# A wait dropped before the eight bursts of scatter DMAs that GpSimd issues inside an attention loop

### What does this kernel compute?

```
x = L0_attn_x                                   # 4 x 1024 x 256, f32
xn = layernorm(x);  x = x + linear_attn(xn) * silu(expert_choice_ffn(xn))
xn = layernorm(x)
s = attention(xn)                               # 16 heads of 64, rotary, causal, 1024 tokens
g = silu(top2_moe(xn))                          # 8 experts, 2 of them for each of 4096 tokens
x = x + s * g
```

### What does the change do?

GpSimd no longer waits for `w_ps` ahead of each of the eight bursts, nor ahead of the counting of the semaphores of the two next stages, which it does once after the eighth burst. The burst now follows the two column writes as soon as the rows loaded earlier are there (`rows_in`). Nothing else moves.

```diff
                             pool.wait_ge(marked, j + 1 + ONE)
                             pool.wait_ge(rows_in[j % 2], 16 * (j // 2 + 1))
-                            pool.wait_ge(w_ps, j * 4 + 1 + ONE)
                             for n in range(TB):
                                 pool.indirect_dma_start(out=d.xd, out_offset=bass.IndirectOffsetOnAxis(ap=d.tok_slot[:, at + n:at + n + 1], axis=0),
                                                         in_=rows[j % 2][:, n * ROW:(n + 1) * ROW], in_offset=None).then_inc(sent, 16)
                         elif j == TOP * B:
-                            pool.wait_ge(w_ps, j * 4 + 1 + ONE)
                             for stage in ("moe", "at2"):
                                 d.signals[stage].count(pool)
```

### What does the profiler show before the change?

The page is one execution under the profiler, slowest core; times in us unless marked ns, Lnnn a source line. Parts: engine busy times, 40 slices in busy tenths (PEclk is TensorE's granted clock), DMA queues, the critical chain, the costliest instruction groups (busy, mean ns, idle before and its releaser), DMA issues. The chain is left out here.

```text
span 2444.5 us, 58172 instructions
## 1 busy us (share of the span) xinstructions
PE 2270.9 (93%) x20696; PEld 1633.5 (67%) x20697; DVE 1391.3 (57%) x3950; ACT 935.8 (38%) x2197; POOL 900.1 (37%) x659
## 2 busy tenths in 40 slices
PE   6999999999996688989899999998999999789996
PEld 5555555666675365656577766776999999656664
DVE  6775323222228776666777888876333333367886
ACT  3211111111115344545555666554222222255663
POOL 4002001444437355555534453432111111247762
PEclk9999999999998898989999999998999999989998
DMA  6013012875447444444333334342866677345552
GB/s 221 18 52 116 32 41 83 268 228 169 111 86 229 121 109 122 120 126 122 107 95 84 100 102 109 99 112 94 283 237 239 238 239 238 97 148 160 148 147 74
DMA packets 163141, 337.64 MB, mean 138 GB/s; under 512 B 25568, under 2 KB 95728, under 8 KB 152656
## 3 DMA queue, kind: packets, MB, share of 16 engines
q1 hardware_dynamic: 142080, 293.37, 38.7%
q0 software_dynamic: 20944, 42.94, 6.9%
HBM read 193.61 MB, written 67.12 MB: 107 GB/s over the span
## 5 line engine op out<-in xcount | busy, mean ns | idle before, releaser
L1671 ACT ACTIVATE at_p<-at_p,at_nmax 128x640 f32<-128x640 f32 (+7 forms) x512 | 393.0, 770 | 213.4 <-DVE at_nmax L1902 210.5
L1603 PE MATMUL at_ps<-kept_big 64*128 64x512 f32 (+3 forms) x1536 | 303.3, 533 | 59.3 <-issue 23.7
L1902 DVE CUSTOM_DVE_ANT_0 at_p<-at_ps,atk_mask 128x512 f32<-128x512 f32 (+3 forms) x512 | 281.4, 582 | 120.1 <-PE at_ps L1603 116.9
L1920 DVE STREAM_TRANSPOSE at_pB<-at_p 128x512 f32<-128x512 f32 (+3 forms) x512 | 278.0, 585 | 98.4 <-PE at_ps L1624 93.6
L1724 POOL TENSOR_TENSOR kept_big<-kept_xg,atk_cos 128x1024 f32<-128x1024 f32 x64 | 151.5, 2367 | 409.0 <-PE at_ps L1603 372.0
L1588 PE MATMUL at_ps<-atk_h,atk_w 128*128 128x512 f32 x512 | 241.1, 615 | 19.6 <-SPq L1386 12.3
L1603 PEld LDWEIGHTS at_ps<-kept_big 64*128 64x128 f32 x1536 | 138.6, 198 | 172.7 <-issue 74.1
L1939 DVE SCALAR_TENSOR_TENSOR kept_big<-at_ps,at_inv,kept_big 128x256 f32<-128x256 f32 x512 | 203.7, 476 | 29.1 <-PE at_ps L1645 29.1
L1065 PE MATMUL ex_ps<-kept_big 128*128 128x512 f32 x480 | 210.1, 596 | 0.9 <-ACT kept_big L1122 0.9
L2021 POOL DMA_INDIRECT z_rows<-late_yo,late_to x71 | 68.8, 969 | 377.5 <-DVE late_yo L2104 377.5
L1624 PEld LDWEIGHTS at_ps<-at_pB,at_v_blocks 32*64 32x64 f32 x8192 | 181.4, 134 | 38.3 <-issue 31.2
(11 more groups left out here) (249 smaller groups left out, 3682.8 us busy)
## 6 DMA issues: line engine op xcount, KB each, us to landing
moe_w<-in_w_w SPq DMA_DIRECT2D x53, 1028.0 KB, 4.4
kept_xg<-kept_xg SPq DMA_DIRECT2D x256, 128.0 KB, 2.3
at_v_blocks<-atk_first_w SPq DMA_DIRECT2D x512, 64.0 KB, 2.0
atk_first_w<-in_w_w SPq DMA_DIRECT2D x18, 1028.0 KB
atk_w<-in_w_qkv SPq DMA_DIRECT2D x32, 384.0 KB, 3.2
slot_in<-kept_big SPq DMA_DIRECT2D x9, 1032.0 KB
kept_big<-in_w_eg SPq DMA_DIRECT2D x16, 512.0 KB, 3.5
kept_big<-in_w_eu SPq DMA_DIRECT2D x16, 512.0 KB, 4.9
```

What stands on the lines that cost most here:

```text
L1603: pe.matmul(banks[e][:, 0:to - at], qkT[e * DH:(e + 1) * DH, n * P:(n + 1) * P], qkT[e * DH:(e + 1) * DH, T + at:T + to], start=True, stop ...
L1671: act.activation(buf, buf, ACT.Exp, bias=nmax[:, unit:unit + 1], scale=-1.0, accum_out=rsum[:, unit:unit + 1]).then_inc(exp_done, 1)
L1902: ins = dve.tensor_tensor_reduce(out=p[unit % LAG][:, at:to], in0=ring[BANK_OF["S", (t, c), e]][:, 0:to - at], in1=mask[:, 0:CH] if to <= ...
L1920: dve.transpose(strided(pB[e][:, t * P:(t + 1) * P], TURN_STEP, keys), tiles(p[unit % LAG][:, 0:keys * P], keys)).then_inc(turned, 1)
```

### How fast was the old version?

| what | value |
|---|---|
| median of 3 runs | 2442.95 us (2442.75 to 2446.24) |
| profiled execution, time and span | 2446.24 us, 2444.5 us |
| granted TensorE clock, mean | 0.965 |
| PE busy | 2270.9 us, 93% |
| DVE busy | 1391.3 us, 57% |
| ACT busy | 935.8 us, 38% |
| POOL busy | 900.1 us, 37% |
| scatter issues (L1784) | 64, median 971 ns, 874.1 to 1180.2 us |

### What did the forecast say?

TensorE was taken to set the pace. Seven bursts each ending the stall 3 us sooner gave 21 us less, less 2 us for the collision: 2443 - 19 = 2424 us, range 2398 to 2453 us.

### Did it help?

The edit cost 1.3% of the run time.

| | time, us | |
|---|---|---|
| before | 2443.51 | median of 4 runs |
| changed | 2475.47 | median of 4 runs, 2471.33 to 2482.53 |
| ratio | 1.0132 | 95% interval 1.0106 to 1.0157 |

A forecast was written before the change was run, and what follows sets the result against it.

The forecast's parts named there:

- what bounds the turns: In the attention turns with the bursts, TensorE was said to set the pace; a turn without a burst takes 33.3 us.
- what the bursts cost in all: Attention turns: a burst lengthens a turn from 33.3 to 40.7 us, 7.4 us in some eight turns, about 59 us.
- the stall ends with the burst: VectorE's first row minima of a turn, held 34.9 us in six waits, were said to go on once the burst drained.
- the sign of moving it: Seven bursts start earlier by the dropped waits (4.7 us); the stall ends 3 us sooner each, 21 us less: faster, 0.6.
- the rival: Stall begins sooner, holding VectorE or ScalarE before W: 1.5 us more in seven turns, 2453 us; slower by over 0.2%, 0.26.
- the mechanism: VectorE's waits at its first row minima were read as code or queue traffic stuck behind the burst's DMAs.
- The collision with the copies of V: Earlier bursts share the DMA engines with the copy of V and the load of the next rows; 2 us loss.
- the wait ahead of the counting of semaphores is off the path: Dropping GpSimd's wait before it counts semaphores, after the eighth burst, was claimed to lie off the path; no size given.

### Why was the prediction wrong?

**The main cause.** In the attention turns the semaphore increments with which TensorE tells the other engines that a matmul is done come late while GpSimd issues its eight indirect DMAs, which takes about 10 us; the last of them reach the other engines some 2 us after the last issue ends. With the same bytes sent by plain DMAs from the same queue at the same place, the kernel took 2392.76 us (one run), a turn from the third burst to the seventh 33.3 us, and no increment was more than 0.11 us late. The wait that the change drops had put this stretch of late increments behind the product with V, over W (the product with Wo), its adds and the next projections. Without it the stretch begins 4.7 us earlier in the turn (9.0 and 6.6 us in the first two), and from the second burst on it falls on the increments of the product with V: in the turn from 961.72 us on, ScalarE's last eviction came at 973.70 us for a matmul that ended at 963.36 us, and W, which needs it, started 10.0 us late. A turn, told from burst to burst, went from 40.9 us to 45 to 46.4 us, and the kernel from 2443.5 to 2475.5 us. With the wait ahead of the bursts put back alone the ratio to the kernel before was 1.0006 (0.9993 to 1.0020).

**Right: what bounds the turns, and what the bursts cost in all.** The forecast read 7.4 us a turn and 59 us in all as the price of the bursts, from the two windows of 40.70 and 33.30 us. With plain DMAs in place of the indirect ones one run won 51.7 us (2392.76 beside 2444.45 us).

**Right: the stall ends with the burst.** The forecast said that what holds VectorE lasts until the burst has drained. In the turns shown of the kernel before and of the changed one the engines go on 2 to 3 us after the start of the last issue.

**Wrong: the sign of moving it.** The step that failed is the one that took an end of the stall 3 us sooner in each of seven turns for a gain of 21 us. The stall did end sooner: VectorE went on 13.2 us after TensorE began the low part of the product with V, where it had been 17.3 us. But nothing was won by it, and the kernel took 32 us more. The step took the end of the stall for what matters and its beginning for given. In the trace before VectorE is idle only from 962.5 us on, with the burst issued from 956.4 us; the stall, though, isn't that piece of idle time but a window over TensorE's increments, about as long as the burst, and it moves as a whole. What it costs is what first waits on an increment in it. At the old place that was ScalarE's evictions of the next projections and VectorE's first minima, with W already done: TensorE stood still for 4.55 us. At the new place it was the eviction ahead of W: 10.02 us.

**Wrong in size: the rival.** The forecast named the case, that the stall begins sooner and holds VectorE or ScalarE before W, and priced it at 1.5 us a turn, 2453 us. It measured 4.1 to 5.6 us in the five turns between the second burst and the seventh. No working stood behind the 1.5 us. The term was too small because TensorE itself waits for the evictions, and because its clock falls in the pause. Stretches of one turn of the changed kernel, the granted clock third from the right:

```profile
964.00:968.00 4.00, 0.42 (x2) 0.00 (x0) 0.00 (x0) 0.38 (x1) 2.95 (x4) 0.80 1.02 338
968.00:972.00 4.00, 0.00 (x0) 0.00 (x0) 0.00 (x0) 0.00 (x0) 2.92 (x3) 0.50 0.84 281
...
976.00:980.00 4.00, 4.00 (x22) 3.48 (x20) 3.25 (x8) 0.00 (x0) 0.00 (x0) 0.50 0.00 0
980.00:984.00 4.00, 4.00 (x16) 1.91 (x14) 3.22 (x8) 0.60 (x1) 0.00 (x0) 1.00 0.11 33
```

The granted clock fell during the 10 us without matmuls, and TensorE ran at 0.50, its lower level of 1.2 GHz, until about 980 us, so that W took 6.47 us where it took 3.62 us before. 10.0 and 2.9 us make 12.9 of the 13.1 us by which this turn of 46.37 us is longer than one without a burst.

**Wrong: the mechanism.** The forecast read the stall as code or queue traffic stuck behind the DMAs. Cutting the scattered rows to 8 of 258 columns left the turns at 44.9 to 46.6 us; cutting the copies of V to 8 of 512 columns left them at 45.1 to 46.5 us; leaving out the load of 1 MB left them at 44.3 to 45.8 us. None of these took the stall away; and with plain DMAs, which moved the same bytes in as many packets and were issued in half the time, there was none. So it doesn't go by the bytes in flight. The collision with the copies of V, for which 2 us were set aside, didn't show: with each burst held back until these copies had landed the stall was still there, 48.8 us in seven waits of ScalarE ahead of its evictions of the transposes (2437.28 us, ratio 0.9982, 0.9965 to 0.9999).

**Right: the wait ahead of the counting of semaphores is off the path**, as the run with that wait alone dropped shows: a ratio of 1.0006 to the kernel before (0.9993 to 1.0020).

What stays open is why TensorE's increments are held, and why in these turns and hardly in others. In an earlier stage of the same kernel GpSimd issues eight indirect DMAs of 128 rows in a row twelve times, and 56 of TensorE's 60 increments in them were recorded within 0.15 us; the other four have no record. Sixteen gathers in a row in a stage before that made one that ScalarE waited for 2.8 us late. The page *SBUF — State Buffer* of the Trainium skill, section "SBUF: two separate sides", tells of a port pair that VectorE and GpSimd take from each other whole, and has TensorE wait on nobody. Nothing here speaks for that port: VectorE's 16 adds took 6.36 us beside the burst as without one, while TensorE's increments were late. No run here shows the path that is blocked. Whether the row numbers, the scattered destinations or the longer issue (0.97 against 0.54 us) makes the difference between the two forms wasn't tried.

### What carries over to other kernels?

A row of idle time whose releaser is no instruction, on two engines that both wait for TensorE and in the same stretch as indirect DMAs issued on GpSimd, may be increments that come late: compare the moment at which they were recorded with the end of the matmul. If so, count which of TensorE's increments fall in the burst, and what waits for them. In this kernel moving such a burst moved a window, whose price was that of the first wait inside it: put it where TensorE's results are least urgent, or, where the rows allow it, send them with plain DMAs. Not every such burst has this price (the twelve in the expert stage had none), so look at the increments first. Before a stall is taken for lack of bandwidth, thin the bytes and keep the count of DMAs.

### What was new of the hardware here?

- Beside eight indirect DMAs of 128 rows, one every 1.28 us on GpSimd, TensorE's semaphore increments in the attention turn shown came up to 10.3 us late, while an increment of ScalarE's in the same stretch was recorded at once. With 8 columns a row in place of 258 the stall was the same.
- In the expert stage of the same kernel twelve bursts of eight indirect DMAs, 11.4 us from the first issue to the last, held none of the 56 recorded increments back by more than 0.15 us; sixteen gathers in a row in an earlier stage made one that ScalarE waited for 2.8 us late (245.03 us, recorded at 247.86 us).
- Eight plain DMAs of the same bytes, one every 0.54 us on the same queue, held none back (at most 0.11 us).
- The last of the held increments came out 0.04 us apart, about 3 us after the start of the last issue.
- The eighth burst, which in both kernels stands behind the copy of `y` and so among the late scores, had increments up to 6.0 us late in the kernel before (1176.67 us, recorded at 1182.64 us), but ScalarE waited only 2.06 and 2.42 us for them. From its first issue to the end of the span it is 1273.3 us before, 1270.7 us in the changed kernel and 1267.5 us with plain DMAs.
